# Causal attention with a mixture-of-experts block: scores computed transposed, in blocks of 256 queries, with the order of the work unrolled

## The edit

The attention part is written anew. The experts' part, the splitting into three products and the mathematics stay.

- **Blocks.** The queries come in 16 blocks `b` of 256. A unit is one block against 256 keys (two key tiles), so block `b` has `b + 1` units and there are 136 units. The first unit of a block is the diagonal one, of which three of four 128x128 squares are computed.
- **Transposed scores.** `scores` has the keys as the loaded operand and 256 queries moving. The result has keys on the partitions, so the exponentials are already what the product with the values needs. `transpose_probs` is gone.
- **Maximum.** A query's maximum now lies across partitions. `running_max` (VectorE) keeps a maximum per partition over a block's units; at the end of a block `transpose_max` (TensorE, 2 transposes), `max_of_queries` (VectorE), `spread_max` (TensorE, 2 transposes) and `save_max` (ScalarE) turn it into `max_all`, which has each query's maximum in all partitions.
- **A ring.** `save_scores` is now a copy by ScalarE into a slot of `ring` (17 slots, 21 from unit 78 on), where the scores of a whole block wait. `shift` (VectorE) subtracts the maximum, `exps` (ScalarE) and `p_high` (ScalarE) follow, and `p_low` (VectorE) writes the low part.
- **Sums.** The values have a column of ones (`VW` is 258), so `weigh_values` gives the sum of a row too.
- **Order.** All is unrolled in steps. Step `s` computes the scores of unit `s`; the product with the values of unit `u` stands at `PV_STEP[u]`, at least 5 steps behind the last scores of its block. Shift, exponential and low part stand 3, 2 and 1 steps ahead of it. There are 156 such steps.
- **Rows.** Normalising moves from VectorE to ScalarE, the transposed rows are written in place (no DMA), and the routing handles two tiles of 128 tokens at once, 16 times.

```diff
-def chunk0(qb, j):
-    return 2 * qb * (qb + 1) + j * (qb + 1)
+LEAD, SUB_AHEAD, EXP_AHEAD, LOW_AHEAD = 5, 3, 2, 1
+BASE_SLOTS, LATE_SLOTS, LATE_FROM = 17, 4, 78
+T_STEP = (None, None, 0, 1, 3, 6, 10, 15, 21, 28, 35, 42, 49, 56, 63, 70)
+        steps.append(max(last(b) + LEAD, steps[-1] + 1 if steps else 0))
+OUT_STEP = [PV_STEP[last(b)] + 1 for b in range(NP2)]
+X2_STEP = [s + 1 for s in OUT_STEP]
+X_STEP = [s + 3 for s in OUT_STEP]
+L_STEP = [s + 5 for s in OUT_STEP]
+R_STEP = [s + 8 for s in OUT_STEP]
...
-            def transpose_probs(n, blocks):
-                pe.wait_ge(probs_ready, n + 1)
-                for b in range(blocks):
-                    ins = nc.tensor.transpose(ps_pt[:, b // 2, (b % 2) * P:(b % 2 + 1) * P],
-                                              probs[:, b * P:(b + 1) * P], ident[:])
...
+            def transpose_max(b):
+                pe.wait_ge(block_max_done, b + 1)
+                if b > 0:
+                    pe.wait_ge(max_all_done, b)
+                for j in range(2):
+                    ins = nc.tensor.transpose(ps_m[:, j * P:(j + 1) * P], block_max[:, j * P:(j + 1) * P], ident[:])
+                ins.then_inc(max_t_ps, 1)
+            def weigh_values(u):
+                b, i = UNITS[u]
+                if i == 0:
+                    pe.wait_ge(v_done, b + 1)
+                    pe.wait_ge(x1_done, 2 * b)
+                pe.wait_ge(p_done, u + 1)
...
+                for b in at_step(R_STEP, s):
+                    rank(b)
+                for b in at_step(L_STEP, s):
+                    logits(b)
+                if s < NU:
+                    scores(s)
+                for b in range(NP2):
+                    if s == last(b) + 1:
+                        transpose_max(b)
+                    if s == last(b) + 2:
+                        spread_max(b)
+                if s in PV_AT:
+                    weigh_values(PV_AT[s])
...
-                V.tensor_scalar(s_sb[:, j % 2, bass.ds(key0, QB)], ps_s[:], 1.0, m, ALU.mult, ALU.max,
-                                accum_out=m).then_inc(scores_saved, 1)
+                    dve.wait_ge(max_chain, u)
+                    so_far = diag_max[:, None, :].to_broadcast([P, 2, 2 * P]) if i == 1 else pair_max[:]
+                    ins = V.tensor_tensor(pair_max[:], to3(slot(u), 2 * P), so_far, ALU.max)
...
+                    m = max_all[:, b % 2:b % 2 + 1, :].to_broadcast([P, 2, 2 * P])
+                    ins = V.tensor_tensor(to3(slot(u), 2 * P), to3(slot(u), 2 * P), m, ALU.subtract)
+                ins.then_inc(shifted, 1)
+            def p_low(u):
+                dve.wait_ge(p_hi_done, u + 1)
+                low(ring_lo[:, SLOT[u], 0:width(u)], slot(u), p_hi[:, u % 2, 0:width(u)]).then_inc(p_done, 1)
...
+            for s in range(END):
+                for b in at_step(OUT_STEP, s):
+                    x1_scale(b)
+                for b in at_step(R_STEP, s):
+                    prepare_rows(b)
+                    scatter(b)
+                for b in at_step(L_STEP, s):
+                    one_hots(b)
```

More of the change, by code:

```diff
@@ new lines, in values @@
+            def values(p):
+                pe.wait_ge(xt_done, p + 1)
+                if p > 0:
+                    pe.wait_ge(v_done, p)
+                for a in range(2):
+                    tok = slice((2 * p + a) * P, (2 * p + a + 1) * P)
+                    ins = three(ps_v[:, a * D:(a + 1) * D],
+                                [((xt_hi[:, c, tok], xt_lo[:, c, tok]), (wb_hi[:, c], wb_lo[:, c]))
+                                 for c in range(DC)])
+                ins.then_inc(v_ps, 1)
@@ L1254, in _ @@
                 w2_low(i)
[L1255 removed]
+            dve.wait_ge(fb_loaded, 32)
             def turn(t, u, r):
```

1358 lines of the change are left out of this document (608 added, 750 removed).

## The computation

```python
x = x + attn(_layernorm(x))          # x: (1, 4096, 256)
x = x + ffn(_layernorm(x))

# attn: Q = x @ Wq.T; K = x @ Wk.T; V = x @ Wv.T
scores = jnp.einsum('bqd,bkd->bqk', Q, K) * scale
scores = jnp.where(causal, scores, -jnp.inf)
attn = jax.nn.softmax(scores, axis=-1)
out = jnp.einsum('bqk,bkd->bqd', attn, V) @ Wo.T

# ffn: 8 experts, W1 (8, 256, 512), W2 (8, 512, 256)
probs = jax.nn.softmax(input @ Wg, axis=-1)
top_vals, top_idx = jax.lax.top_k(probs, 2)      # renormalised
y = relu(xm @ W1 + b1) @ W2 + b2                 # weighted sum over the 2 experts of a token
```

## The kernel as it stood

| | us |
|---|---|
| median of 3 runs | 868.1 (866.02 to 868.94) |
| profiled execution: its own time | 867.63 |
| its span, from first to last instruction | 865.9 |
| TensorE busy | 794.1 (92%) |
| VectorE busy | 539.3 (62%) |
| ScalarE busy | 352.7 (41%) |
| GpSimd busy | 287.7 (33%) |

### Profiler output for the unedited kernel

How to read it: one execution, slowest core, us unless ns; L and a number is a source line. 1 busy time by engine, 2 the same in 40 slices (tenths; PEclk the granted TensorE clock), 3 DMA queues, 4 the chain that set the end, 5 groups by cost and what they waited for, 6 DMA issues and landing times.

```text
span 865.9 us, 23026 instructions
## 1 busy us (share of the span) xinstructions
PE 794.1 (92%) x5439; PEld 716.9 (83%) x5440; DVE 539.3 (62%) x1761; ACT 352.7 (41%) x905; POOL 287.7 (33%) x554
## 2 busy tenths in 40 slices
PE   4788999999999999999999999861999999999995
PEld 3677889899899989999999999750788998899895
DVE  3466666775765666566645555477766666666663
ACT  2233333444444444444444444562333334333342
POOL 4114442432322322122112222065244444444344
PEclk9899999999999999999999999995999999999998
DMA  5222321211110111101101100493244444454443
GB/s 165 80 74 74 98 67 55 98 61 61 49 51 28 62 53 49 36 31 42 37 24 30 68 25 19 155 373 112 47 81 78 73 73 75 79 78 68 79 78 40
DMA packets 55440, 63.35 MB, mean 73 GB/s; under 512 B 5872, under 2 KB 50672, under 8 KB 55024
## 3 DMA queue, kind: packets, MB, share of 16 engines
q1 hardware_dynamic: 40720, 43.04, 16.1%
q0 software_dynamic: 13568, 18.90, 12.5%
q10 hardware_dynamic: 1120, 1.06, 0.4%
HBM read 30.43 MB, written 24.15 MB: 63 GB/s over the span
## 4 chain that ended last, share of the span: by engine, by line
PE 84%; issue 4%; DVE 4%; POOL 3%; DMA 2%; ACT 2%; POOLq 0%; SPq 0%; DVEq 0%; ACTq 0%
PE ps L397 68%; PE ps L471 7%; PE ps L649 4%; PE ps L625 2%; PE ps L508 1%; PE ps L426 1%; PE ps L500 1%; DMA xt_lo<-xs_lo 1%; DVE pt_lo L884 1%; ACT pt_hi L730 1%; POOL xg_rows L1399 1%; POOL hot L1371 1%; ACT probs L722 1%; DMA s_sb<-in_L_attn_Wk 1%; POOL rstd L1355 1%
## 5 line engine op out<-in xcount | busy, mean ns | idle before, releaser
L1443 POOL DMA_INDIRECT out<-y_sb,xf x71 | 110.7, 1560 | 151.4 <-ACT y_sb L854 118.7
L397 PE MATMUL ps<-v_hi,pt_hi 128*128 (+1 forms) x528 | 151.5, 287 | 8.4 <-DVE pt_lo L884 7.7
L884 DVE TENSOR_TENSOR pt_lo<-ps,pt_hi 128x256 fp32r<-128x256 f32 (+1 forms) x272 | 101.3, 412 | 91.5 <-ACT pt_hi L730 89.9
L397 PE MATMUL ps<-v_hi,pt_lo 128*128 (+1 forms) x528 | 149.3, 283 | 0.0
L397 PE MATMUL ps<-v_lo,pt_hi 128*128 (+1 forms) x528 | 149.0, 282 | 0.0
L730 ACT CAST pt_hi<-ps 128x256 fp32r<-128x256 f32 (+1 forms) x144 | 52.9, 367 | 196.2 <-PE ps L471 196.2
L947 DVE TENSOR_SCALAR_CACHE_REDUCE s_sb<-ps,run_max 128x512 f32 (+1 forms) x112 | 84.1, 751 | 66.6 <-PE ps L397 66.3
L397 PE MATMUL ps<-xt_hi,q_hi 128*128 (+4 forms) x288 | 121.3, 421 | 0.4 <-DVE q_lo L884 0.3
L397 PEld LDWEIGHTS ps<-v_hi,pt_hi 128*128 128x128 f32 x528 | 100.4, 190 | 19.4 <-issue 10.2
L397 PE MATMUL ps<-xt_hi,q_lo 128*128 (+4 forms) x288 | 110.3, 383 | 0.0
L397 PE MATMUL ps<-xt_lo,q_hi 128*128 (+4 forms) x288 | 110.0, 382 | 0.0
(11 more groups left out here) (166 smaller groups left out, 1766.4 us busy)
## 6 DMA issues: line engine op xcount, KB each, us to landing
xf<-xg_rows SPq DMA_DIRECT2D x71, 130.0 KB, 2.2
w_lo<-in_L_ffn_W SPq DMA_DIRECT2D x16, 512.0 KB, 9.1
x_res<-in_L_attn_in_features SPq DMA_DIRECT2D x32, 128.0 KB, 2.1
xt_hi<-xs_hi SPq DMA_DIRECT2D x16, 256.0 KB, 2.6
xt_lo<-xs_lo SPq DMA_DIRECT2D x16, 256.0 KB, 2.5
out<-x SPq DMA_DIRECT2D x32, 128.0 KB, 1.7
x_in<-in_L_attn_in_features SPq DMA_DIRECT2D x14, 256.0 KB, 2.9
b_sb<-in_L_ffn_b SPq DMA_DIRECT2D x3, 1024.0 KB, 13.2
```

The source lines that it names most:

```text
L397: ins = nc.tensor.matmul(dst, a, b, start=start and k == 0, stop=stop and k == n - 1, skip_group_check=not check)
L884: return V.tensor_tensor(dst, src, high.bitcast(F32), ALU.subtract)
L1443: G.indirect_dma_start(out=out, out_offset=bass.IndirectOffsetOnAxis(ap=xf[:, u, C_TOK:C_TOK + 1].bitcast(U32), axis=0), in_=y_sb[:, u], i ...
```

## A guess before measuring

TensorE was taken to bound the kernel: first scores at 23.3, plus 460 work, 11 unpriced and 36 waits end attention at 530; with 26 to the experts and 263 for them, 819 us of span, so 821 us, range 788 to 850.

## Measured

| | before | after |
|---|---|---|
| median, us | 867.4 (866.02 to 868.94) | 823.9 (823.14 to 824.46) |
| profiled execution: its own time, its span | 867.63, 865.9 | 823.14, 821.3 |

A forecast was written before the change was run, and what follows sets the result against it.

The forecast's parts named there:

- TensorE's work in attention, priced: Attention: 3552 matmuls at 0.118 us, 420 us, plus transposes, operand changes, logits and rank products, sum 460 us.
- what the prices miss: Attention: 20 us unpriced in the kernel before (early clock, slow starts of 32 tiles), of which 11 were kept.
- 58 us of transposes go: Attention on TensorE: 528 transposes at 0.11 us vanish; maxima and wider diagonal give back 12 us, net 46 us.
- The doubt about the filling of the spare rows: Start: ScalarE waits for a fill queued on GpSimd behind four statistics; priced at nothing, up to 3 us without cover.
- hand-over: Block ends: VectorE's output, shift and `p_low` make TensorE wait about 1.0 us in 13 blocks, 13 us.
- first 14 steps: Start of attention: VectorE needs 55 us against TensorE's 50, and small blocks hide little; 12 us of waits.
- last 20 steps: End of attention: steps of 1.42 us with hardly any scores, VectorE needing 1.3 us plus weight splitting; 5 us of waits.
- GpSimd's term: Attention: 6 us of waits for places where scatter and scaling meet.
- Two signs: Signs of being wrong: waits for GpSimd's one-hots or scales in the first 150 us; its small-tile instructions at 0.6 us or more.
- the case that was called covered: First 8 blocks: small GpSimd instructions each held 0.3 us need 146 us, within TensorE's about 158 us.
- the rival: GpSimd falls behind: held 0.5 us per small instruction 844 us, chance 0.13; held 0.75 us 896 us, chance 0.06.
- The maximum's chain: Block ends: if two TensorE crossings miss two steps, every block waits about 3.5 us, 864 us in all; chance 0.03.

The follow-up runs named there:

- The run with ScalarE's order: Kernel after, with `gate_exp` behind the step's `p_high`, `save_scores` and exponentials, and `normalise` one step later from pair 8 on; 815.3 us, ratio 0.940.
- the routing later: Kernel after with `gate_exp` and `normalise` later, block output behind `shift` and `p_low`, and routing one step later from block 4 to 14; 818.5 us, ratio 0.944.
- W1 later: Kernel after, with the splitting of the last three experts' W1 moved from steps 136 to 139 to steps 154 to 157; 825.2 us.
- the last run: Kernel after with `gate_exp` and `normalise` later, block output behind `p_low`, routing one step later and the last three W1 splits later; 821.4 us, ratio 0.947.

## Afterwards

### Why the prediction was right, and where its steps were off

The forecast was 821 us, 788 to 850. 823.9 us were measured. The mechanism was right: TensorE bounds the new kernel, and the transposes were worth more than the whole gain. That the sum came within 3 us is luck in part, since errors in its terms cancel.

| step | predicted | measured in the trace after |
|---|---|---|
| first scores | 23.3 | 21.2 |
| TensorE's work in attention, priced | 460 | 475.7 with the next row |
| what the prices miss | 11 | |
| waits | 36 | 33.7 |
| end of attention | 530 | 530.6 |
| way to the experts | 26 | 25.8 |
| experts | 263.1 | 264.9 |

- *The bound and the gain.* Right: the run with the transposes put back gives the whole gain away. The price of 0.11 us for a transpose came out as 53.0/528 = 0.10 us of TensorE's time. So the term "58 us of transposes go" was too large by about 5 us, and net of the waits that they cover they are worth 48. The runs do not explain the 43.5 us in full: 48 for the transposes less 22 for the maximum, 8 for the earlier start less 4 for the way to the experts and the experts make 30. Some 14 us are left to what no run separates: routing in pairs, 16 block ends instead of 32 tiles, no loops. The prediction had the last two as 9 of its 20 missing us.
- *The start.* 2.1 us better than priced. The doubt about the filling of the spare rows came true in part: ScalarE waited 0.86 us for that DMA, behind the first scores.
- *TensorE's work.* 475.7 us against 460 + 11: 4.7 too little. The pace is 2.88/24 = 0.120 us instead of 0.118, which is 7 us on 3552 matmuls. The clock of 0.94 from 21 to 100 us costs another 4.7 us, and the 0.83 from 100 to 120 us and the 0.92 from 500 to 531 us up to 6 us more, in part while TensorE waited. So the remainder of 11 us had the right order of size, for reasons that were only half named.
- *Waits.* The total is right and its parts are not. Predicted hand-over 13, first 14 steps 12, GpSimd 6, last 20 steps 5. Measured at ten block ends 5.6 us (0.2 to 1.3 each), in the first 14 steps 5, in the last 20 steps 8. GpSimd's term was too small: 9.6 us in three places (5.5, 2.5 and 1.7). Another 5.4 us had no term at all: 3.0 for VectorE's `slots`, 1.4 for `q_lo`, 0.8 for the copy of the transposed rows (`x2t`), 0.2 for a maximum. So the hand-over and the first steps were 14 us cheaper than priced, and that hid 12 us of waits elsewhere. That the total fits is luck.
- *GpSimd's mechanism.* That scatters and scaling meet was named, and it is the 2.5 us at 253.9 us, through `normalise`. The larger part, 7.2 us (5.5 and 1.7), came through `gate_exp` at the head of ScalarE's queue, ahead of `p_high`. The prediction did not speak of that instruction. The run with ScalarE's order shows it: 3.9 of the 7.2 us went with one step of delay. Two signs that the prediction had named as speaking against it did show in part: these waits lie in the first 150 us, and GpSimd's `x_rstd` (L1212, two columns) took 0.97 us on the mean.
- *Held GpSimd instructions.* A one-hot takes 514 ns, which is 0.3 us above the 0.2 of the prediction's formula. That is the case that was called covered, and well below the 0.5 and 0.6 from which the rival would have decided. GpSimd did not fall behind as a whole; it was late in single places.
- *VectorE's price.* Two SBUF inputs were priced at 0.6 us and take 0.68 to 0.69. A unit costs 2.05 us, inside the 1.8 to 2.1 that were given.
- *The maximum's chain.* It was given two steps and got through: the waits for `block_max` are 0.2 to 1.7 us in five blocks, with 1.5 us in the last one, far from 3.5 us in every block. But the maximum as a whole costs 22 us: 11 are waits, and 11 are TensorE's time at work with up to 5.5 us of clock in it. The prediction had 7 for its transposes.
- *The tail and the experts.* The tail was right within 0.2 us. The experts were called untouched and take 1.8 us more. This was seen in every run in the new order (264.8 to 266.4 us; 263.3 where the old order lost its transposes), with the same number of matmuls and 2.2 us more of their busy time. No run asked why, so this stays open.

### What to carry to other kernels

Where each engine has one fixed queue, the releaser in a wait's row is only the last link. Read back over the engines until an instruction turns up that needs nothing from the one it stood behind: here a 0.2 us exponential held TensorE up for 7.2 us by its place. Before moving an instruction, list all that it releases, buffers too; of five moves tried alone one made the sum of TensorE's waits clearly shorter (33.7 to 27.4 us), and the others mostly gave a wait another name. Read the granted clock beside the median before a difference of 2 or 3 us is put down to an order. And when work is taken from the bounding engine, price the first of a group apart from the others, and count what the waits get back.

### What the runs showed of the hardware

- A group of four 128x128 transposes between runs of matmuls costs 0.41 us, with 0.08 us of it in the first matmul behind it. Three fewer of the four save only 0.24 us.
- A VectorE instruction on 512 float32 columns with two SBUF inputs takes 0.68 to 0.69 us, as long as one that reads PSUM (692 ns).
- The same one-hot instruction on GpSimd takes 312, 409 and 514 ns on the mean in the kernel before, in the one without the maximum and in the one after, in the order of how many two-SBUF-input instructions VectorE has.
- An exponential of 512 columns on ScalarE takes 634 ns, and took 730 when it also took the negated maximum as its bias and summed each row; which of the two it is was not tried.
- Four scatters in a row, each an indirect DMA that takes GpSimd 1.1 us on the mean, with 0.3 us between two, hold it for 5 us. ScalarE stood still for 8.24 and 9.29 us around them, for a GpSimd result of two columns.
- The granted clock did not follow the wait alone. Near 254 us TensorE waited 2.46 us in the kernel after and 2.93 us with the routing later, and the clock stayed at 1.00 from 240 to 260 us. It waited 2.46 us with W1 later and 2.92 us in the last run, and the clock was 0.91 and 0.83 there.
